# Attention's reciprocals five steps further back on VectorE

## The chip, the cores and the metric

One Trainium2 chip, all 8 of its cores. Each core runs the same program on its own sequence of 2048 tokens of width 1024; no core waits for another. The metric is the device time of the slowest core in microseconds. A core has five engines with queues of their own: TensorE (PE, its weight loads PEld), VectorE (DVE), ScalarE (ACT), GpSimd (POOL) and SyncE (SP, which issues transfers). They meet only through semaphores.

## What is computed

Two layers, each x + mixer(layernorm(x)), then x + ffn(layernorm(x)). Layer 0 is a chunked state-space mixer and a mixture of experts, layer 1 is attention and a low-rank feed-forward. The change touches layer 1's attention:

```python
qkv = (x @ Wqkv + bqkv).reshape(B, L, 3, n_heads, head_dim)
scores = jnp.einsum('bqhd,bkhd->bhqk', q, k) / math.sqrt(head_dim)
scores = scores + slopes[None, :, None, None] * bias[None, None]   # -slope * |i - j|
probs = jax.nn.softmax(scores, axis=-1)
out = jnp.einsum('bhqk,bkhd->bqhd', probs, v).reshape(B, L, D)
return out @ Wout + bout
```

Softmax's division is done last: a unit's values are summed with weights exp(score) x exp(-slope x distance), the weights' sum, the denominator, comes along as one more column of the values, and the result is multiplied by the reciprocal of the denominators.

## The kernel before

The 16 heads go in 8 pairs p, the 2048 queries in 4 blocks qc of 512. A unit is u = 4p + qc, 32 in all. A step is one tile of 128 keys of a unit, for both heads of the pair: scores 128 x 1024. Tiles whose decay makes them nothing are left out in the first pairs, so that the 32 units have 7, 10, 10, 7, 9, 13, 13, 9, 13, 16, 16, 13 steps, and from unit 12 on 16 each: 456 steps, numbered 0 to 455. `U_FIRST[u]` and `U_LAST[u]` are a unit's first and last step (U_LAST is 6, 16, 26, 33, 42, 55, 68, 77, 90 for units 0 to 8, 135 for unit 11, 151 for unit 12, then 16 more each).

A step runs through the engines so. TensorE writes the scores into pR or pG in turn (L1643). ACT takes the exponential into one of four buffers eS (L1672). DVE multiplies it by the table toep of the pair (L1689, a bf16 multiply out of SBUF). TensorE sums the values into pY, bank A with head one and its denominator in row 64 (L1658), bank B with head two (L1662), two to three steps behind the scores. Between, TensorE computes the next pair's q, k, v in small pieces (L1543, L1539), and DVE evacuates each finished block (L1555 to L1563). In the last pair there are none of these.

At a unit's end (`dve_unit_end`, an odd step right behind the last) DVE waits until pY is complete and until POOL is done with the unit before last (`u_nm`), since stA and stB have two buffers, and copies pY into stA and stB (L1708, L1709). TensorE's first value matmul of the next unit waits for these copies. From there the denominators go a long way, as they lie in one row and are wanted, inverted, on 64 rows:

- SP stores both rows to HBM (L1729, L1731), waits, loads them back spread as 128 x 8 into dent (L1734);
- DVE inverts them (L1678, `dve_inverse`), waiting for that load (`dn_ld`);
- SP waits for the reciprocal, stores it (L1738), waits, and loads it twice, broadcast to 64 rows, into invb (L1742);
- POOL multiplies stA and stB by invb into OT (L1776, L1778) and signals `u_nm`.

SP works strictly unit by unit: it is held by `rc_set` until the reciprocal is there, and only behind unit u's broadcasts does it go on to unit u+1's denominators. Where u+1 opens a pair from 1 to 6 it first issues the load of the next table (toep, 1984 KB, L1726). POOL too goes unit by unit; behind the last unit of a pair it issues the load of wq (768 KB, L1769), and behind unit 27 that of wo (1024 x 1024 weights, L1773).

Where the reciprocal stands among DVE's steps is set by one line, `R_STEP` (L292): behind the multiply (and evacuation) of step min(U_LAST[u] + 9, U_LAST[u+1] + 1). Unit 31's stands behind the loop.

Of the kernel before, what the change touches and what calls it, by code (L numbers as in the profile page):

```python
# [225 lines left out]
NSTEP = len(STEPS)  # L226
U_FIRST = {}
U_LAST = {}
# [60 lines left out]

FFN_AUX, AUXI = ffn_aux()  # L290

R_STEP = {min(U_LAST[u] + 9, U_LAST[u + 1] + 1): u for u in range(31)}  # L292


def build_program():
# [17 lines left out]
    with contextlib.ExitStack() as stack:  # L313
# [1235 lines left out]
        def dve_qkv_evac(dve, p, kind, b):  # L1549
            r = qkv_index(p, kind, b)  # L1550
            ps = pring[r % 2]
            dve.wait_ge(q_mm, r + 1)
            sl = slice(b * 512, (b + 1) * 512)
            if kind == "q":
                ins = dve.tensor_scalar(qk[:, p % 2, 0, sl], ps[:, :], bqkv[:, p:p + 1], 0.125,  # L1555
                                        ALU.add, ALU.mult)
            elif kind == "k":
                ins = dve.tensor_scalar_add(qk[:, p % 2, 1, sl], ps[:, :],
                                            bqkv[:, 8 + p:9 + p])
            elif kind == "v":  # L1560
                ins = dve.tensor_scalar_add(OT[:, p, sl], ps[:, :], bqkv[:, 16 + p:17 + p])
            else:
                ins = dve.tensor_copy(  # L1563
                    vt[:, p % 2, b * 8:(b + 1) * 8, :]
                    .rearrange("p t (x c) -> p t x c", c=64)[:, :, 0:3:2, :],
                    ps[:, :].bitcast(BF16).rearrange("p (t x c) -> p t x c", t=8, x=2))
            ins.then_inc(q_ev, 1)
# [108 lines left out]
        def dve_inverse(dve, u):  # L1676
            dve.wait_ge(dn_ld, 16 * (u + 1))
            dve.reciprocal(rct[:, u % 2, :], dent[:, u % 2, :]).then_inc(rc_set, 1)  # L1678

        def dve_attention(dve):  # L1680
            for i in range(NSTEP + 3):
                if i < NSTEP:
                    p, qc, kt, lo, hi = STEPS[i]
                    if i == U_FIRST[4 * p]:
                        dve.wait_ge(t_ld[p % 2], 16 * (p // 2 + 1))
                    dve.wait_ge(sc_ex, i + 1)
                    off = qc * 512 - kt * 128 + 1920
                    es = eS[:, i % 4, :].rearrange("p (h c) -> p h c", h=2)[:, :, lo:hi]
                    dve.tensor_tensor(es, es, toep[:, p % 2, :, off + lo:off + hi],  # L1689
                                      ALU.mult).then_inc(sc_al, 1)  # L1690
                    if i % 2 == 1 or i == NSTEP - 1:
                        for pp, kind, b, k in QKV_FILL[i - 1] * (i % 2) + QKV_FILL[i]:
                            if k == 3:
                                dve_qkv_evac(dve, pp, kind, b)
                if i in R_STEP:
                    dve_inverse(dve, R_STEP[i])
                if i % 2 == 1:
                    for j in (i - 2, i - 1):
                        if j in U_LAST.values():
                            dve_unit_end(dve, j)  # L1700
            dve_inverse(dve, 31)

        def dve_unit_end(dve, j):
            u = 4 * STEPS[j][0] + STEPS[j][1]
            dve.wait_ge(pv_mm, j + 1)
            if u >= 2:
                dve.wait_ge(u_nm, u - 1)
            dve.tensor_copy(stA[0:65, u % 2, :], pY[0:65, 0:512]).then_inc(u_ea, 1)  # L1708
            dve.tensor_copy(stB[:, u % 2, :], pY[:, 512:1024]).then_inc(u_ev, 1)  # L1709
# [248 lines left out]
        with nc.Block() as blk:  # L1958
# [18 lines left out]
            @blk.vector  # L1977
            def vector_program(dve):
                dve_layer0(dve)
                dve_experts(dve)  # L1980
                dve_apply(dve)
                dve_combine(dve)
                dve_attention(dve)
                dve_wo(dve)
                dve_ffn(dve)
# [69 lines left out]
```

## Time and profile before

| | us |
|---|---|
| median of 3 runs | 2497.61 (2496.76 to 2498.97) |
| profiled execution | 2498.37 |
| its span on the slowest core (core 1) | 2496.8 |
| spans of the 8 cores | 2472.4 to 2496.8 |
| TensorE busy | 2233.5 (89%) |
| DVE busy | 1487.7 (60%) |
| ACT busy | 960.8 (38%) |
| POOL busy | 335.3 (13%) |

A row of a timeline gives the start in us from the span's start, the duration in us, the engine, the line of the kernel, the operation, what it writes and reads, and in brackets how long its engine idled ahead of it and what ended that; "x2" are two instructions in one row. A row of the table of waits gives who waited for whom, the total in us, how often, and the longest. A transfer's row on SP or POOL is its issue, not its landing.

### The profile page before, as it was taken

The numbers are of one execution on the slowest core, as the hardware profiler recorded it, in microseconds if no ns is written. First come the engines' busy times: TensorE is split into PE (matmuls) and PEld (weight loads), VectorE is DVE, ScalarE is ACT, GpSimd is POOL, SyncE is SP. The second block draws the span as 40 slices with busy tenths as digits, with TensorE's granted clock in tenths as the row PEclk, the third lists the DMA queues.
The fourth block names the chain that finished last, engine by engine and source line by source line (L and its number), as shares of the span: only waits on it lengthen the run. The fifth ranks groups of instructions, "written<-read, shape, count | busy, mean of one in ns | idle before, by whom it ended". The sixth has DMA issues, their size and how long they took to land.

```text
span 2496.8 us, 37104 instructions; the slowest of 8 cores (2472.4 to 2496.8 us)
## 1 busy us (share of the span) xinstructions
PE 2233.5 (89%) x12272; PEld 1019.1 (41%) x12272; DVE 1487.7 (60%) x2003; ACT 960.8 (38%) x1175; POOL 335.3 (13%) x346
## 2 busy tenths in 40 slices
PE   2899997799999999999999999159899999978898
PEld 2455554354444444444444455023333333323443
DVE  5355555558675575757556533567687777767422
ACT  5455553240101101010110122155577777874665
POOL 0000000000000000000000244013121111114600
PEclk9999997899999999999999999579899999999999
DMA  5031151859999999999999555871222220124212
GB/s 157 14 56 18 22 80 20 278 136 153 147 152 154 151 154 152 153 152 152 153 151 154 172 197 191 269 259 27 64 64 60 59 60 14 47 51 115 56 51 85
DMA packets 69011, 287.25 MB, mean 115 GB/s; under 512 B 18256, under 2 KB 18528, under 8 KB 50144
## 3 DMA queue, kind: packets, MB, share of 16 engines
q0 software_dynamic: 32928, 186.97, 41.8%
q1 hardware_dynamic: 35184, 97.81, 11.6%
q8 instruction: 111, 1.82, 0.3%
q14 instruction: 68, 0.56, 0.1%
q10 hardware_dynamic: 720, 0.09, 0.0%
HBM read 395.25 MB, written 45.88 MB: 177 GB/s over the span
## 4 chain that ended last, share of the span: by engine, by line
PE 75%; DVE 7%; DMA 6%; ACT 5%; issue 4%; DVEq 2%; SPq 0%; ACTq 0%; POOL 0%; POOLq 0%
PE pR L1046 12%; PE pG L1046 12%; PE pY L1046 12%; PE pR L585 5%; PE pY L1658 4%; ACT eS L1672 3%; PE pY L1662 3%; PE pR L591 3%; PE pS L1543 2%; PE pY L1893 2%; PE pG L1643 2%; PE pT L1543 2%; PE pR L1289 2%; PE pR L1643 2%; PE pG L1289 2%
## 5 line engine op out<-in xcount | busy, mean ns | idle before, releaser
L1689 DVE TENSOR_TENSOR eS<-eS,toep 128x1024 bf16<-128x1024 bf16 (+2 forms) x456 | 341.6, 765 | 138.7 <-ACT eS L1672 135.2
L1046 PE MATMUL pY<-wout,win 128*128 128x512 bf16 x1368 | 323.7, 380 | 1.1 <-DVE xres L1011 1.1
L1046 PE MATMUL pR<-wout,win 128*128 128x512 bf16 x1368 | 323.2, 379 | 0.4 <-DVE wsel L1263 0.3
L1046 PE MATMUL pG<-wout,win 128*128 128x512 bf16 x1360 | 322.7, 381 | 0.1
L1672 ACT ACTIVATE eS<-pR 128x1024 bf16<-128x1024 f32 (+2 forms) x228 | 222.2, 975 | 127.1 <-PE pR L1643 102.7
L1672 ACT ACTIVATE eS<-pG 128x1024 bf16<-128x1024 f32 (+3 forms) x228 | 225.9, 991 | 21.3 <-PE pY L1662 16.0
L1263 DVE TENSOR_TENSOR wacc<-pG,wacc 128x1024 f32<-128x1024 f32 x128 | 156.8, 1225 | 107.2 <-PE pG L1046 106.5
L1263 DVE TENSOR_TENSOR wacc<-pY,wacc 128x1024 f32<-128x1024 f32 x128 | 156.8, 1225 | 102.6 <-PE pY L1046 102.1
L1263 DVE TENSOR_TENSOR wacc<-pR,wacc 128x1024 f32<-128x1024 f32 x128 | 156.8, 1225 | 87.2 <-PE pR L1046 85.8
L1046 PEld LDWEIGHTS pY<-wout,win 128*128 128x128 bf16 x1368 | 133.7, 98 | 162.7 <-issue 2.4
L1046 PEld LDWEIGHTS pR<-wout,win 128*128 128x128 bf16 x1368 | 133.5, 98 | 161.9 <-issue 1.3
L1046 PEld LDWEIGHTS pG<-wout,win 128*128 128x128 bf16 x1360 | 132.9, 98 | 160.9 <-issue 2.3
L1658 PE MATMUL pY<-eS,vt 128*65 128x512 bf16 (+2 forms) x456 | 174.7, 385 | 25.1 <-DVE eS L1689 13.9
L585 PE MATMUL pR<-lnT,ipw 128*128 128x512 bf16 x768 | 185.3, 387 | 0.5 <-ACT xraw L622 0.2
L1662 PE MATMUL pY<-eS,vt 128*128 128x512 bf16 (+2 forms) x456 | 168.4, 372 | 4.1 <-DVE stB L1709 3.3
L1471 POOL DMA_DIRECT2D win<-w_in x64 | 33.8, 528 | 953.2 <-PE pR L1046 353.2
L1082 ACT ACTIVATE wacc<-pR 128x1024 f32<-128x1024 f32 x22 | 22.6, 1028 | 269.3 <-PE pR L1046 269.3
L545 PE MATMUL pT<-ident,ln_tm 128*128 128x128 bf16 x256 | 25.1, 257 | 103.1 <-ACT ln_tm L537 61.0
L1643 PE MATMUL pG<-qk 64*128 64x512 bf16 (+3 forms) x456 | 86.9, 372 | 31.0 <-ACT eS L1672 30.6
L1776 POOL TENSOR_TENSOR OT<-stA,invb 64x512 bf16<-64x512 f32 x32 | 43.6, 1362 | 490.0 <-DMA invb<-inv 490.0
L585 PEld LDWEIGHTS pR<-lnT,ipw 128*128 128x128 bf16 x768 | 71.4, 99 | 82.9 <-issue 14.1
L1923 ACT ACTIVATE Hs<-pY,b 128x512 bf16<-128x512 f32 x128 | 87.5, 691 | 41.4 <-PE pY L1893 41.4
(298 smaller groups left out, 3119.0 us busy)
## 6 DMA issues: line engine op xcount, KB each, us to landing
win<-w_in POOLq DMA_DIRECT2D x64, 1024.0 KB, 10.8
wout<-w_outT POOLq DMA_DIRECT2D x64, 1024.0 KB, 16.5
toep<-toep SPq DMA_DIRECT2D x8, 1984.0 KB, 8.6
xs<-x SPq DMA_DIRECT2D x16, 512.0 KB, 5.3
xres<-x SPq DMA_DIRECT2D x4, 2048.0 KB, 32.2
mid<-xres SPq DMA_DIRECT2D x16, 512.0 KB, 3.4
yA<-ys_rows SPq DMA_DIRECT2D x16, 512.0 KB, 6.1
yB<-ys_rows SPq DMA_DIRECT2D x16, 512.0 KB, 7.4
```

The lines of the kernel that those rows point to most:

```text
L585: ins = pe.matmul(ps, ipw[:, m % 4, dt, :], lnT[:, dt, b * 512:(b + 1) * 512], start=(dt == 0), stop=(dt == ND - 1))
L591: ins = pe.matmul(ps, dg[:, m % 2, k, :], xraw[:, m % 2, b * 512 + k:b * 512 + k + 512], start=(k == 0), stop=(k == 3))
L1046: ins = pe.matmul(acc[n % 3][:, nh * 512:(nh + 1) * 512], win[c % 3][:, a, dt * 128:(dt + 1) * 128], wout[c % 3][:, a, nh * 512:(nh + 1) * ...
L1263: dve.tensor_tensor(dst, acc[n % 3][:, :], wacc[:, dt, :], ALU.add).then_inc(p_dve, 1)
L1289: ins = pe.matmul(ps[:, nh * 512:(nh + 1) * 512], xgT[:, b % 3, a, :], wsel[a][:, bass.ds(halves[nh], 512)], start=(a == 0), stop=(a == 7))
L1543: ins = pe.matmul(ps[:, :], wq[:, p % 2, a, w0:w0 + 128], lnT[:, a, b * 512:(b + 1) * 512], start=(a == 0), stop=(a == 7))
L1643: ins = pe.matmul(pS2[i % 2][:, h * 512 + lo:h * 512 + hi], qk[hb:hb + 64, p % 2, 1, kt * 128:(kt + 1) * 128], qk[hb:hb + 64, p % 2, 0, qc ...
L1658: pe.matmul(pY[0:65, lo:hi], vt[:, p % 2, kt, 0:65], eS[:, j % 4, lo:hi], start=first, stop=last, skip_group_check=True)
L1662: pe.matmul(pY[:, 512 + lo:512 + hi], vt[:, p % 2, kt, 64:192], eS[:, j % 4, 512 + lo:512 + hi], start=first, stop=last, skip_group_check= ...
L1672: act.activation(eS[:, i % 4, :].rearrange("p (h c) -> p h c", h=2)[:, :, lo:hi], pS2[i % 2][:, :].rearrange("p (h c) -> p h c", h=2)[:, : ...
L1689: dve.tensor_tensor(es, es, toep[:, p % 2, :, off + lo:off + hi], ALU.mult).then_inc(sc_al, 1)
L1923: act.activation(Hs[:, j % 4, :], pY[:, (j % 2) * 512:(j % 2) * 512 + 512], AF.Gelu_apprx_tanh, bias=b1[:, fs:fs + 1]).then_inc(v1_ge, 1)
```

## The change

Two numbers: the reciprocal of unit u stands behind step min(U_LAST[u] + 14, U_LAST[u+1] + 4). The loop gets one turn more, and an assertion sees to it that there are 31 different steps in the units' order.

```diff
--- before.py
+++ after.py
@@ -289,7 +289,8 @@
 
 FFN_AUX, AUXI = ffn_aux()
 
-R_STEP = {min(U_LAST[u] + 9, U_LAST[u + 1] + 1): u for u in range(31)}
+R_STEP = {min(U_LAST[u] + 14, U_LAST[u + 1] + 4): u for u in range(31)}
+assert len(R_STEP) == 31 and sorted(R_STEP, key=R_STEP.get) == sorted(R_STEP)
 
 
 def build_program():
@@ -1678,7 +1679,7 @@
             dve.reciprocal(rct[:, u % 2, :], dent[:, u % 2, :]).then_inc(rc_set, 1)
 
         def dve_attention(dve):
-            for i in range(NSTEP + 3):
+            for i in range(NSTEP + 4):
                 if i < NSTEP:
                     p, qc, kt, lo, hi = STEPS[i]
                     if i == U_FIRST[4 * p]:
```

Step numbers before and after: unit 0 from 15 to 20, unit 1 from 25 to 30, unit 2 from 34 to 37, unit 3 from 42 to 46, unit 4 from 51 to 56, unit 6 from 77 to 81, unit 7 from 86 to 91, unit 8 from 99 to 104, all others 5 further too. The added line shifts the line numbers behind it by one: L1689 is L1690, L1708 is L1709. In the rows below, DVE's queue in order, TENSOR_TENSOR eS<-eS,toep is the multiply of a step, TENSOR_SCALAR or COPY into qk, OT, vt an evacuation, COPY stA and stB a unit's end.

DVE around the end of unit 3, before; the reciprocal is unit 2's:

```order
L1555 TENSOR_SCALAR qk<-pS,bqkv 128x512
L1689 TENSOR_TENSOR eS<-eS,toep 128x1024 x3
L1678 RECIPROCAL rct<-dent 128x8
L1689 TENSOR_TENSOR eS<-eS,toep 128x1024
L1708 COPY stA<-pY 65x512
L1709 COPY stB<-pY 128x512
L1689 TENSOR_TENSOR eS<-eS,toep 128x1024 x2
L1555 TENSOR_SCALAR qk<-pT,bqkv 128x512
```

The same place after:

```order
L1690 TENSOR_TENSOR eS<-eS,toep 128x1024 x4
L1709 COPY stA<-pY 65x512
L1710 COPY stB<-pY 128x512
L1690 TENSOR_TENSOR eS<-eS,toep 128x1024 x2
L1556 TENSOR_SCALAR qk<-pT,bqkv 128x512
L1679 RECIPROCAL rct<-dent 128x8
L1690 TENSOR_TENSOR eS<-eS,toep 128x1024 x2
```

Unit 2's reciprocal moved from ahead of unit 3's copies to behind them.

DVE around the end of unit 8, before; the reciprocal is unit 7's:

```order
L1678 RECIPROCAL rct<-dent 128x8
L1689 TENSOR_TENSOR eS<-eS,toep 128x1024
L1689 TENSOR_TENSOR eS<-eS,toep 128x2x384
L1689 TENSOR_TENSOR eS<-eS,toep 128x2x256
L1558 TENSOR_SCALAR qk<-pT,bqkv 128x512
L1689 TENSOR_TENSOR eS<-eS,toep 128x2x128
L1689 TENSOR_TENSOR eS<-eS,toep 128x1024
L1708 COPY stA<-pY 65x512
L1709 COPY stB<-pY 128x512
```

The same place after:

```order
L1690 TENSOR_TENSOR eS<-eS,toep 128x2x384
L1690 TENSOR_TENSOR eS<-eS,toep 128x2x256
L1559 TENSOR_SCALAR qk<-pT,bqkv 128x512
L1690 TENSOR_TENSOR eS<-eS,toep 128x2x128
L1690 TENSOR_TENSOR eS<-eS,toep 128x1024
L1679 RECIPROCAL rct<-dent 128x8
L1709 COPY stA<-pY 65x512
L1710 COPY stB<-pY 128x512
```

Unit 7's reciprocal moved to right ahead of unit 8's copies, so that SP is released for unit 8's table load and denominators only there.

## Rows read from the trace of the kernel before

**Rows 1.** The head of the page of the slowest core.
```profile
span 2496.8 us, 37104 instructions; the slowest of 8 cores (2472.4 to 2496.8 us)
```

**Rows 2.** Waits from 1690 to 2295 us: total us, times, longest.
```profile
DVE rct L1678 <- DMA dent<-den: 18.4, 4, 8.3
...
PE pY L1658 <- DVE eS L1689: 13.9, 7, 8.1
...
PE pY L1658 <- DVE stA L1708: 11.2, 14, 1.4
```

**Rows 3.** The tile toep: instructions, ns min/median/max, first and last start.
```profile
L1689 DVE TENSOR_TENSOR eS<-eS,toep x456: 240/692/2830, 1691.2 to 2268.7; 128x1024 bf16<-128x1024 bf16 x137, 128x768 bf16<-128x768 bf16 x6, 128x256 bf16<-128x256 bf16 x5, 128x512 bf16<-128x512 bf16 x4
```

**Rows 4.** Timeline of DVE, reciprocals: start, us, instruction, idle before.
```profile
1726.55 0.19 DVE L1678 RECIPROCAL rct<-dent 128x8 f32<-128x8 f32 x1
...
1748.04 0.20 DVE L1678 RECIPROCAL rct<-dent 128x8 f32<-128x8 f32 x1
...
1768.33 0.20 DVE L1678 RECIPROCAL rct<-dent 128x8 f32<-128x8 f32 x1 [8.28 <-DMA dent<-den]
...
1815.56 0.19 DVE L1678 RECIPROCAL rct<-dent 128x8 f32<-128x8 f32 x1
...
1831.23 0.20 DVE L1678 RECIPROCAL rct<-dent 128x8 f32<-128x8 f32 x1 [1.10 <-DMA dent<-den]
...
2004.29 0.19 DVE L1678 RECIPROCAL rct<-dent 128x8 f32<-128x8 f32 x1
...
2225.31 0.20 DVE L1678 RECIPROCAL rct<-dent 128x8 f32<-128x8 f32 x1 [4.10 <-DMA dent<-den]
```

**Rows 5.** Timelines of SP, POOL and PE: loads beside the denominators.
```profile
1752.81 0.52 SPq L1726 DMA_DIRECT2D toep<-toep  x1
...
1760.46 0.59 POOL L1769 DMA_DIRECT2D wq<-Wqkv  x1
...
1818.48 0.53 SPq L1726 DMA_DIRECT2D toep<-toep  x1
...
2211.95 0.59 POOL L1773 DMA_DIRECT2D wo<-Wout  x1
...
2221.95 0.34 SPq L1734 DMA_DIRECT2D dent<-den  x1
...
2226.25 0.38 PE L1658 MATMUL pY<-eS,vt 128*65 128x512 bf16 x1 [1.80 <-DVE eS L1689]
```

**Rows 6.** Timelines around unit 3's end.
```profile
1734.22 1.74 POOL L1778 TENSOR_TENSOR OT<-stB,invb 64x512 bf16<-64x512 f32 x1
...
1739.03 0.69 DVE L1708 COPY stA<-pY 65x512 f32<-65x512 f32 x1 [1.07 <-PE pY L1662]
...
1740.42 0.38 PE L1658 MATMUL pY<-eS,vt 128*65 128x512 bf16 x1
```

**Rows 7.** Timelines around the ends of units 8 and 18.
```profile
1820.90 0.69 DVE L1708 COPY stA<-pY 65x512 f32<-65x512 f32 x1 [0.44 <-PE pY L1662]
...
1820.91 1.26 POOL L1776 TENSOR_TENSOR OT<-stA,invb 64x512 bf16<-64x512 f32 x1 [7.68 <-DMA invb<-inv]
...
2011.06 1.62 POOL L1778 TENSOR_TENSOR OT<-stB,invb 64x512 bf16<-64x512 f32 x1
...
2011.78 1.46 DVE L1689 TENSOR_TENSOR eS<-eS,toep 128x1024 bf16<-128x1024 bf16 x1 [0.22 <-ACT eS L1672]
...
2015.32 0.69 DVE L1708 COPY stA<-pY 65x512 f32<-65x512 f32 x1 [0.23 <-PE pY L1662]
...
2016.53 1.28 DVE L1689 TENSOR_TENSOR eS<-eS,toep 128x1024 bf16<-128x1024 bf16 x2
2017.73 0.68 DVE L1563 COPY vt<-pS 128x1024 bf16<-128x1024 bf16 x1
2018.73 0.69 DVE L1689 TENSOR_TENSOR eS<-eS,toep 128x1024 bf16<-128x1024 bf16 x1 [0.33 <-ACT eS L1672]
...
2020.47 0.38 PE L1658 MATMUL pY<-eS,vt 128*65 128x512 bf16 x1
```

## Prediction

> **What bounds the kernel now.** I first took the span of the slowest core [rows 1], then the attention stretch alone, since only there a denominator is inverted: its table of waits says what other engines lose to DVE [rows 2], and the tile row of the score multiplies says how long the stretch is [rows 3]. 456 multiplies start between 1691.2 and 2268.7 us: 577.5 us, 1.27 us a step. TensorE or, in the last pair, ScalarE with it sets that pace. DVE sets it only where TensorE waits for DVE: 13.9 us for a multiplied tile, 8.1 of it in one piece, and 11.2 us for the copy that empties pY at a unit's end [rows 2]. DVE itself waits 18.4 us in reciprocals for their denominators, in four places. Three are inside the steps: unit 4 (8.28 us), unit 8 (1.10), unit 28 (4.10) [rows 4]; the fourth (5.0 us, what is left of 18.4) is unit 31, whose reciprocal stands behind the loop in both kernels and doesn't move.
>
> **The change, part by part.** Nothing is added or removed. 31 reciprocals of 0.2 us move back: by 5 steps in most units, by 3 or 4 where the next unit is short (unit 2 from step 34 to 37, 3 from 42 to 46, 6 from 77 to 81). The longer loop (NSTEP + 4) holds no work in its last turn: 0. But each reciprocal also releases, on SP, the store of the inverse, its two broadcasts, behind them the next table load, and the next unit's denominators; and on POOL the two multiplies and then the load of wq or wo. All of that slides by some 5 x 1.27 = 6 us against the steps. I go through the places.
>
> *Unit 28.* POOL's load of wo starts at 2211.95, about a step ahead of that unit's copies; the denominators' second transfer can then be issued only at 2221.95 [rows 5]. Unit 27's reciprocal five steps later puts wo at about 2218, five steps (6 us) behind where it was. By then the denominators have had some 5 us alone for two small transfers; in the units without a load beside them both transfers fitted into nine steps with no wait at all. The wait goes, or nearly. TensorE lost 1.80 us to it directly [rows 5], and the multiplies behind it ran late; bounds 0 and -4.1, I take -2.1, near the 1.80.
>
> *Unit 4.* Both ends of this path move. From unit 3's reciprocal (1748.04) to unit 4's (1768.33) lie 20.3 us [rows 4]: inverse out, load of toep at 1752.81, the denominators behind it, wq at 1760.46 beside them [rows 5]. The 9 steps between took 20.3 - 8.3 = 12.0 us, 1.33 each. Now unit 3 stands at step 46 and unit 4 at 56: ten steps, 13.3 us, against the same 20.3 (or 18.4, if the inverse is out after the 2.9 us that unit 7 shows, 1815.56 to 1818.48, and not the 4.8 us here). So the wait stays, at 5.1 to 7.0 us: one step is won, not five. -1.3 to -3.2, I take -2.2.
>
> *Unit 8.* Here it becomes worse. Unit 7's reciprocal moves from step 86 to 91, right ahead of unit 8's own copies. The toep load used to have 3.8 us of start before unit 8's denominators came; now it is issued 2.9 us behind that reciprocal and they stand right behind it in SP's queue, as at unit 4, where toep to inverse-ready took 1768.33 - 1752.81 = 15.5 us. 2.9 + 15.5 = 18.4 us against 13 steps at the pace of steps 86 to 99, 15.67 - 1.10 = 14.6 us [rows 4]: a wait of 3.8 us for 1.10. If the transfers take only the 12.7 us from toep to ready that unit 8 shows now, it is 1.0 us. So 0 to +2.7; I take +2.2, nearer the row with the same queue order. Units 12, 16, 20 and 24 have a toep load ahead too, but 16 steps (20 us) between the two reciprocals: 0.
>
> *Ends of the short units.* The copies into stA and stB wait for POOL to be done with unit u-2. Unit 1's reciprocal starts at 1726.55, POOL is done at 1734.22 + 1.74 = 1735.96: 9.4 us. Five steps later (21.5 us for the 17 steps to 1748.04, 1.26 each) that is 1732.9 + 9.4 = 1742.3 us, and unit 3's copy wants to start at 1739.03 [rows 6]: 3.3 us late, of which 0.7 is covered, as TensorE needs the copied bank at 1740.42 and the copy ends at 1739.72. The single steps there are a little quicker than 1.26, which leaves 1.9 to 2.6. Unit 2's copy meets unit 0 within half a us: covered. Unit 2's reciprocal (step 37) then stands two multiplies behind the delayed copies, and unit 4's copy, nine steps behind unit 3's, waits again: 0 to 1.7 us. Queued behind these waits on DVE are all multiplies; TensorE waits for them and for pY. Together +1.9 to +4.3, I take +2.5. From unit 5 on the units are long enough: POOL is done 2 us or more ahead of the copies.
>
> *Ends of the long units.* POOL's two multiplies slow those of DVE: a multiply of 0.69 us takes 1.46 us beside POOL's second one (2011.78, POOL 2011.06 to 2012.68) [rows 7]. Today that falls on the last three steps ahead of a unit's end. POOL's second one started 2011.06 - 2004.29 = 6.8 us behind the reciprocal. Five steps of 1.27 us later it starts at 2017.4, with the first, some 1.3 us long, right ahead of it, from 2016.1. The copies begin at 2015.32 and read PSUM; unit 8's ran with POOL's first operation of unit 7 from its first moment (1820.91 against 1820.90) and took 0.69 us, no longer than others [rows 7]. So POOL beside the copies costs nothing. What is hit are the multiplies right behind, at 2016.53, which run back to back since DVE is behind just there. Pushed by POOL's second operation they end up to 1.2 us later (plus what POOL's first runs past the copies, 0 to 0.9, I take 0.5), then the evacuation (2017.73), then the multiply of 2018.73. DVE idled 0.33 us ahead of that one, and its tile was taken at 2020.47, 1.05 us after its end (2019.42). So a boundary costs 1.2 + 0.5 - 0.33 - 1.05 = 0.3 us in the middle, 0 where POOL starts with the copies or no evacuation stands there, 1.2 + 0.9 - 1.38 = 0.7 where it starts late; an evacuation ahead of the reciprocal makes it late in half of the units. With 16 such boundaries (ends of units 13 to 28), half at 0.7 and half at 0.1, that is 0.4 each: +6.4. Against it, the slow multiplies ahead of the ends go: TensorE's 11.2 us for the copies in 14 places are 0.8 each, of which a part was DVE coming late; -3, between 0 and -6. Net +3.4, with bounds -6 and +11.
>
> *The rule for this.* The Trainium skill (SBUF — State Buffer, Who interferes with whom) says that a DVE instruction with two SBUF inputs and a GpSimd instruction that reads SBUF exclude each other, the later one blocked for the whole of the other. The 1.46 us of rows 7 agrees: 2012.68 less 2011.78 is 0.90 blocked, 0.56 left. By that rule alone every boundary would be charged its block in full, 16 x 1.2 = 19 us; with the slack of rows 7 taken off it is the first rival below.
>
> Sum: -2.1 - 2.2 + 2.2 + 2.5 + 3.4 = +3.8 us. The profiled execution took 2498.4 (span 2496.8), 0.8 above the median of 2497.6; on the median that is **2501.4 us**, +0.15%. A measurement of this kernel can tell about 0.2% (5 us) from no change, so the forecast is "no difference", leaning slow.
>
> **Rivals.**
> *POOL against DVE behind every long end* (slower). All 16 boundaries at 0.7 us, nothing given back ahead of the ends: 11.2 for 3.4, so +11.6: 2509 us. It decides from some 0.3 us a boundary on, net of what is given back (16 x 0.3 = 4.8). For it: the multiplies at 2016.53 are back to back, DVE has no idle time there. Against: 1.05 us of slack two steps on. Chance 0.27.
> *The short units' chain* (slower): unit 3's and unit 4's copies late by 3.3 and 2.4 us with nothing covered, and unit 8 at its upper bound: 5.7 for 2.5 and 2.7 for 2.2, so 3.8 + 3.2 + 0.5 = +7.5: 2505 us. For it: the 9.4 us that POOL is done behind a reciprocal, and a unit 3 of only seven steps. Against: the 0.7 us of cover in rows 6. Chance 0.10.
> *The waits simply go* (faster): the new place lies behind every landing, TensorE gets back the 8.1 us of unit 4, 1.8 of unit 28 and 0.8 of unit 8, and POOL is neutral: -10.7: 2487 us. For it: the 8.28 us in rows 4. Against: unit 3's reciprocal moves too, and the whole queue with it. With half of that and quick ends, 2491. Chance 0.13.
> That the move does nothing at all (every place covered, 2497.6) lies within the forecast's own band.
>
> **How the numbers follow.** Forecast 0.50, slower by the two rivals 0.37, faster 0.13. The range leaves out most of the faster case and the last part of the slower: 2493 to 2509 us; it also takes in the bounds of the largest term (-6 to +11 around 3.4, partly offset by the others). Faster by over 0.2%: 0.13, within: 0.50, slower: 0.37.
>
> **What would show it.** In the table of DVE's waits for denominators: unit 28 gone, unit 4 at 5 to 7 us, unit 8 at 1 to 4, unit 31 as before. A new wait of DVE for POOL ahead of the copies of unit 3, 2 to 3 us. The long copies of multiplies (over 1.1 us) in the first steps behind a unit's end instead of the last ahead of it, and the same number of them. If unit 4's wait is gone, my reading of SP's queue is wrong; if the stretch from unit 12 to 27 grows by over 8 us, the port case is right; if it shrinks, the slow multiplies ahead of the ends were dearer than I took them.

## The result and the profile after

The changed kernel takes 2491.4 us, against 2498.7 us for the kernel before in the same rounds: a ratio of 0.9969, 95% interval 0.9956 to 0.9982. It is faster by 0.3%. The forecast was 2501.4 us and "no difference, leaning slow": the sign is the other one, and the time lies below the range given (2493 to 2509). Timed once more, the two gave 0.9965 (0.9950 to 0.9979). Some executions of every kernel fall into a slower state of the chip, so every time from here on is the median of the others, and every ratio and interval is of those alone. A ratio is not the plain quotient of the two medians and can differ from it by up to 0.0006.

The head of the page of the changed kernel; its profiled execution took 2492.2 us:

```profile
span 2490.7 us, 36874 instructions; the slowest of 8 cores (2472.5 to 2490.7 us)
```

Waits of the attention stretch on its slowest core, core 0 (total us, times, longest), which answer to [rows 2]:

```profile
PE pY L1659 <- DVE stA L1709: 15.8, 15, 6.3
...
DVE rct L1679 <- DMA dent<-den: 14.1, 3, 6.5
...
DVE stA L1709 <- POOL OT L1779: 3.8, 2, 2.5
PE pY L1659 <- DVE eS L1690: 2.9, 4, 1.3
```

DVE's waits for denominators fell from 18.4 us in four places to 14.1 in three. TensorE now waits 2.9 us for multiplied tiles where it waited 13.9, and 15.8 for the copies where it waited 11.2. Part of the wait changed its name: unit 4's reciprocal, which still waits, now stands right ahead of unit 5's copies, and the longest wait for a copy is 6.3 us. There is a new row, DVE waiting for POOL ahead of the copies.

The reciprocals of units 4, 8 and 28 (start, us, instruction, idle before), against [rows 4]:

```profile
1775.03 0.20 DVE L1679 RECIPROCAL rct<-dent 128x8 f32<-128x8 f32 x1 [6.48 <-DMA dent<-den]
...
1837.08 0.20 DVE L1679 RECIPROCAL rct<-dent 128x8 f32<-128x8 f32 x1 [1.93 <-DMA dent<-den]
...
2222.78 0.20 DVE L1679 RECIPROCAL rct<-dent 128x8 f32<-128x8 f32 x1
```

Unit 4 still waits, 6.48 us for 8.28; unit 8 waits longer, 1.93 for 1.10; unit 28 does not wait. Over the eight cores unit 4 waits 4.1 to 6.5 us (5.7 to 8.3 before), unit 8 1.7 to 4.4 (0.4 to 4.2).

Unit 3's copy and TensorE's first value matmul behind it, against [rows 6]:

```profile
1741.96 0.69 DVE L1709 COPY stA<-pY 65x512 f32<-65x512 f32 x1 [2.55 <-POOL OT L1779]
...
1742.80 0.38 PE L1659 MATMUL pY<-eS,vt 128*65 128x512 bf16 x1 [0.76 <-DVE stA L1709]
```

The copy waited for POOL and TensorE lost 0.76 us. Beside unit 28, against [rows 5]:

```profile
2211.84 0.34 SPq L1735 DMA_DIRECT2D dent<-den  x1
...
2214.24 0.59 POOL L1774 DMA_DIRECT2D wo<-Wout  x1
```

wo's load is issued 2.4 us behind the denominators' second transfer, and no longer ahead of it. The end of unit 18, against [rows 7]:

```profile
2012.49 0.69 DVE L1709 COPY stA<-pY 65x512 f32<-65x512 f32 x1 [0.47 <-PE pY L1663]
...
2012.92 1.26 POOL L1777 TENSOR_TENSOR OT<-stA,invb 64x512 bf16<-64x512 f32 x1 [15.00 <-DMA invb<-inv]
...
2013.10 0.68 DVE L1710 COPY stB<-pY 128x512 f32<-128x512 f32 x1
...
2013.70 2.72 DVE L1690 TENSOR_TENSOR eS<-eS,toep 128x1024 bf16<-128x1024 bf16 x2
...
2014.24 1.62 POOL L1779 TENSOR_TENSOR OT<-stB,invb 64x512 bf16<-64x512 f32 x1
...
2016.34 0.68 DVE L1564 COPY vt<-pS 128x1024 bf16<-128x1024 bf16 x1
2016.94 2.04 DVE L1690 TENSOR_TENSOR eS<-eS,toep 128x1024 bf16<-128x1024 bf16 x3
...
2017.76 0.38 PE L1659 MATMUL pY<-eS,vt 128*65 128x512 bf16 x1
```

POOL starts 0.43 us into the copies (forecast: 0.8). The two multiplies behind them take 2.72 us where they took 1.28. The evacuation starts 3.85 us behind the copies' start (2.41 before) and the multiply behind it 4.45 us (3.41 before), 1.04 us later. The value matmul that takes its tile runs at 2017.76, 5.27 us behind the copies' start, where it ran 5.15 us behind: 0.1 us of the 1.04. The value matmul of the next step is back in its old place, 7.08 us behind the copies' start for 7.07 before.

Over all cores, POOL starts between 0.5 us ahead of the copies and 2.7 us behind their start at the ends of units 13 to 28, in the median 0.76 behind. A core counts 12 to 15 multiplies over 1.1 us in units 13 to 27, in steps 2 to 5 of a unit; before, it was 22 to 25, most of them in steps 13 to 15. The prediction wanted the same number of them in the new place.

How long units 13 to 27 take is read from the first multiply of unit 13 and that of unit 28. Before, on the slowest core:

```profile
1893.68 0.69 DVE L1689 TENSOR_TENSOR eS<-eS,toep 128x1024 bf16<-128x1024 bf16 x1 [0.99 <-ACT eS L1672]
...
2192.00 0.69 DVE L1689 TENSOR_TENSOR eS<-eS,toep 128x1024 bf16<-128x1024 bf16 x1 [0.31 <-ACT eS L1672]
```

298.3 us. After, on the slowest core:

```profile
1891.89 0.69 DVE L1690 TENSOR_TENSOR eS<-eS,toep 128x1024 bf16<-128x1024 bf16 x1 [0.98 <-ACT eS L1673]
...
2187.97 0.69 DVE L1690 TENSOR_TENSOR eS<-eS,toep 128x1024 bf16<-128x1024 bf16 x1 [0.38 <-ACT eS L1673]
```

296.1 us. The table gives such stretches as medians over the eight cores, from the starts of the multiplies; it is the measure of the experiments too.

| us | units 0-3 | 4-7 | 8-11 | 12 | 13-27 | 28-31 | all, mean | shortest to longest core |
|---|---|---|---|---|---|---|---|---|
| before | 45.3 | 62.8 | 68.9 | 20.3 | 298.7 | 76.6 | 574.6 | 570.4 to 579.0 |
| changed | 45.4 | 64.5 | 69.4 | 20.4 | 296.1 | 73.9 | 570.2 | 568.5 to 571.9 |
| changed, timed again | 45.3 | 63.7 | 68.1 | 20.4 | 296.1 | 75.4 | 569.4 | 568.4 to 571.1 |

The short units lose some 2 us, the long ones give 2.6, the last pair 2.7. Between the two executions of the changed kernel units 4 to 11 and the last pair differ by 0.8 to 1.5 us a stretch; units 13 to 27 are steady. The metric is the slowest core, and there is more to win there than in the mean. The longest stretch of multiplies on any core was core 2's before (first and last start in the tile row):

```profile
L1689 DVE TENSOR_TENSOR eS<-eS,toep x456: 244/692/2826, 1685.4 to 2264.4; 128x1024 bf16<-128x1024 bf16 x137, 128x768 bf16<-128x768 bf16 x6, 128x256 bf16<-128x256 bf16 x5, 128x512 bf16<-128x512 bf16 x4
```

and core 5's after:

```profile
L1690 DVE TENSOR_TENSOR eS<-eS,toep x456: 272/692/2828, 1687.3 to 2259.2; 128x1024 bf16<-128x1024 bf16 x137, 128x768 bf16<-128x768 bf16 x6, 128x256 bf16<-128x256 bf16 x5, 128x512 bf16<-128x512 bf16 x4
```

579.0 and 571.9 us, 7.1 less. Before, four cores held 576.7 us or more and four 572.3 or less; after, no core is over 571.9.

### The profile page after: what moved, and what is told of

It is laid out like the page before. It is cut to its first block, busy times and chain, and to the rows that moved or that the text cites. A ratio compares the mean times of both kernels' runs of the same rounds, so it can differ in the third digit from the quotient of the medians.

```text
span 2490.7 us, 36874 instructions; the slowest of 8 cores (2472.5 to 2490.7 us)
## 1 busy us (share of the span) xinstructions
PE 2213.1 (89%) x12042; PEld 1017.7 (41%) x12272; DVE 1480.2 (59%) x2003; ACT 960.9 (39%) x1175; POOL 350.4 (14%) x346
## 4 chain that ended last, share of the span: by engine, by line
PE 74%; DVE 7%; DMA 5%; ACT 5%; issue 5%; DVEq 2%; SPq 0%; POOL 0%; another core or an unknown queue 0%; ACTq 0%; POOLq 0%
PE pR L1047 12%; PE pY L1047 12%; PE pG L1047 11%; PE pR L586 4%; ACT eS L1673 4%; PE pY L1659 4%; PE pY L1663 3%; PE pR L592 3%; PE pG L1644 2%; PE pY L1894 2%; PE pT L1544 2%; PE pS L1544 2%; PE pG L1290 2%; DMA yB<-ys_rows 2%; PE pR L1290 2%
## 5 line engine op out<-in xcount | busy, mean ns | idle before, releaser
L1690 DVE TENSOR_TENSOR eS<-eS,toep 128x1024 bf16<-128x1024 bf16 (+2 forms) x456 | 332.3, 742 | 136.9 <-ACT eS L1673 133.1
L1659 PE MATMUL pY<-eS,vt 128*65 128x512 bf16 (+2 forms) x456 | 174.2, 383 | 19.9 <-DVE stA L1709 15.8
L586 PE MATMUL pR<-lnT,ipw 128*128 128x512 bf16 x739 | 179.4, 386 | 2.6 <-ACT xcO L627 0.6
L1663 PE MATMUL pY<-eS,vt 128*128 128x512 bf16 (+2 forms) x419 | 153.9, 370 | 3.5 <-DVE stB L1710 2.7
L1777 POOL TENSOR_TENSOR OT<-stA,invb 64x512 bf16<-64x512 f32 x32 | 59.8, 1868 | 467.0 <-DMA invb<-inv 467.0
```

Of the source, the lines that this page charges most:

```text
L586: ins = pe.matmul(ps, ipw[:, m % 4, dt, :], lnT[:, dt, b * 512:(b + 1) * 512], start=(dt == 0), stop=(dt == ND - 1))
L1659: pe.matmul(pY[0:65, lo:hi], vt[:, p % 2, kt, 0:65], eS[:, j % 4, lo:hi], start=first, stop=last, skip_group_check=True)
L1663: pe.matmul(pY[:, 512 + lo:512 + hi], vt[:, p % 2, kt, 64:192], eS[:, j % 4, 512 + lo:512 + hi], start=first, stop=last, skip_group_check= ...
```

## The experiments

The theory after the result has three parts. (P) In the long units, DVE's multiplies beside POOL's were on the path ahead of a unit's end, and beside or behind the copies they are not. (W) Unit 28's wait went since wo's load moved behind the denominators. (Q) The waits at units 4 and 8 are the order in SP's queue, and neither place of the reciprocal takes them away. Rival to P: the long units gain from something else, such as transfers at other moments. Rival to Q: wq's load makes the waits.

### Only the long units

```diff
-R_STEP = {min(U_LAST[u] + 9, U_LAST[u + 1] + 1): u for u in range(31)}
+R_STEP = {min(U_LAST[u] + (14 if 12 <= u <= 26 else 9), U_LAST[u + 1] + (4 if 12 <= u <= 26 else 1)): u for u in range(31)}
```

> Only the reciprocals of units 12 to 26 move (9 to 14 steps behind the end); all others stand as before. If the gain of the long units comes from POOL's multiplies leaving the steps ahead of a unit's end and falling on the copies out of PSUM (port theory), units 13 to 27 get shorter by some 3 us in all, as in the changed kernel, and nothing else changes: about -3 us, 2496. If the gain is only that of waits for denominators that vanish (wait theory), these units hold no such wait and nothing changes, 2499. My prediction's term for these ends said +3.4.

Units 13 to 27 took 296.4 us (298.7 before, 296.1 in the changed kernel); all else stayed within the scatter of the waits at units 4, 8 and 28. In every run of the study that keeps the old place there these units took 298.4 to 299.5 us, in every one with the new place 296.1 to 296.6. First multiplies of units 13 and 28 on its slowest core:

```profile
1890.28 0.69 DVE L1689 TENSOR_TENSOR eS<-eS,toep 128x1024 bf16<-128x1024 bf16 x1 [0.98 <-ACT eS L1672]
...
2187.50 0.69 DVE L1689 TENSOR_TENSOR eS<-eS,toep 128x1024 bf16<-128x1024 bf16 x1 [0.37 <-ACT eS L1672]
```

The time was 2495.5 us for 2496.7, ratio 0.9990 (0.9967 to 1.0013): too little to tell from no change by the clock, but the units show the gain, and the sign of my term for them was wrong.

### Only unit 27

The same line with `u == 27`.

> Only unit 27's reciprocal moves. Wait theory: the wait of 2.6 to 4.1 us at unit 28 is gone, since wo's load starts behind the denominators; the last pair (units 28 to 31) gets shorter by 2 to 3 us: 2496 to 2497. Port theory adds nothing here. If the last pair keeps its length, the gain there came from the places of units 28 to 30 and not from wo.

Units 28 to 31 took 74.0 us for 76.6, as in the changed kernel (73.9); 2493.9 us for 2496.7, ratio 0.9989 (0.9977 to 1.0000). The waits for denominators, and unit 28's reciprocal without one:

```profile
DVE rct L1678 <- DMA dent<-den: 14.3, 3, 9.2
...
2219.08 0.20 DVE L1678 RECIPROCAL rct<-dent 128x8 f32<-128x8 f32 x1
```

So W holds, and the places of units 28 to 30 add nothing that shows. That it is wo's load is read from the landings. In the kernel before, unit 28's denominators landed 0.1 to 0.3 us behind wo on all eight cores, 13 to 14 us after wo was issued; here and in the changed kernel they had landed 10 us or more ahead of it. The wait was 2.6 to 4.1 us and the last pair got 2.6 back; I had taken 2.1. The gain is not sharp: the last pair took 75.4 us in the changed kernel's other execution, and 77.2 to 78.1 us in other kernels that keep unit 27's old place and all of POOL's work.

### Only the short units

The same line with `u <= 11`.

> Only units 0 to 11 move. Expected from the changed kernel's profile: unit 4 (the step counts) longer by 1.7 us through a wait of unit 3's copies for POOL, unit 9 longer by 2 through unit 8's longer wait for denominators, some of it given back at units 5, 6 and 10: between 0 and +2 us, 2499 to 2501; waits for denominators 4 to 6.5 us at unit 4 and 2 to 4 at unit 8. If the waits that shrink at unit 4 are what made the changed kernel faster, this one is faster by 2 us or more.

No gain: 2497.9 us for 2496.7, ratio 1.0006 (0.9995 to 1.0017), and the mean stretch 576.4 us for 574.6. Unit 4 is 1.7 us longer, as expected. One thing was not expected, a wait at unit 12 on all eight cores, 1.9 to 3.5 us. The row of waits for POOL, and unit 12's reciprocal:

```profile
DVE stA L1708 <- POOL OT L1778: 3.8, 2, 2.5
...
1901.38 0.20 DVE L1678 RECIPROCAL rct<-dent 128x8 f32<-128x8 f32 x1 [2.07 <-DMA dent<-den]
```

Unit 11's reciprocal, and with it a table load, had moved five steps towards unit 12's, which had stayed. With both moved the distance is 16 steps again and the changed kernel has no wait there. The places are worth something only relative to one another.

The three parts by themselves move the mean stretch by -1.5, -2.9 and +1.8 us, -2.6 in all, and the time by -0.10%, -0.11% and +0.06%. The whole change moves them by -4.4 us and -0.31%. The wait at unit 12, which only the last part has, is some of the difference; the rest lies within the intervals, and nothing shows a cause for it.

### POOL's multiplies cut to 8 columns

```diff
-                pool.tensor_tensor(OT[0:64, p, sl], stA[0:64, u % 2, :],
-                                   invb[0:64, u % 2, :], ALU.mult)
+                pool.tensor_tensor(OT[0:64, p, sl.start:sl.start + 8], stA[0:64, u % 2, 0:8],
+                                   invb[0:64, u % 2, 0:8], ALU.mult)
```

and the second one likewise, in the kernel before. The other 504 columns of each unit's output are left out, so this kernel only serves to price.

> The kernel before, with POOL's two multiplies of each unit cut from 512 to 8 columns (the rest of attention's output is not computed); places of the reciprocals as before. It prices POOL's collisions: port theory expects units 12 to 27 at least 3 us shorter in all (as in the changed kernel, or more, as no collision is left), with no multiply of DVE over 0.8 us. If the multiplies are as long as before or the units keep their length, the collision is not what the change took away. Waits for denominators at units 4, 8, 28 stay.

Units 13 to 27 took 295.7 us, and no multiply in them was over 0.74 us. First multiplies of units 13 and 28 on its slowest core:

```profile
1877.20 0.69 DVE L1689 TENSOR_TENSOR eS<-eS,toep 128x1024 bf16<-128x1024 bf16 x1 [0.98 <-ACT eS L1672]
...
2172.86 0.69 DVE L1689 TENSOR_TENSOR eS<-eS,toep 128x1024 bf16<-128x1024 bf16 x1 [0.38 <-ACT eS L1672]
```

This prices the collisions of the kernel before in these units: 298.7 - 295.7 = 3.0 us. The changed kernel, with all of POOL's work, is 0.4 us over it (296.1). So the change takes away nearly all that can be had there. The whole kernel took 2482.0 us for 2496.7 (0.9944, 0.9922 to 0.9965), since units 4 to 7 (59.3 for 62.8 us) and the last pair (74.9 for 76.6) get shorter too. There the waits for denominators did not stay as expected: 3.3 to 5.5 us at unit 4 for 5.7 to 8.3, 1.7 to 3.3 at unit 28 for 2.6 to 4.1. POOL, done sooner, issues wq and wo sooner.

### Reciprocals 16 and 6 steps behind the end

The same line with 16 (and 16) for units 12 to 26. Both kernels of this section were executed once, so only their units are compared.

> Units 12 to 26 at 16 steps behind the end instead of 9 or 14, the rest as before. POOL's two multiplies then start some 2.5 us later against the copies than in the changed kernel and fall wholly on DVE's multiplies behind the copies. If the changed kernel's place is good because the copies out of PSUM cover one of POOL's two, units 13 to 27 are longer here than there by 0.3 us or more each (20 us becomes 20.3), 4 us or more in all. If the slack behind the copies swallows both, they keep the changed kernel's lengths (19.2, 20.1, 19.25, 20.8).

Units 13 to 27 took 296.3 us: the lengths of the changed kernel, so my reading that the copies must cover one of POOL's two was wrong. The end of unit 18, both of POOL's behind the copies:

```profile
2015.21 0.69 DVE L1708 COPY stA<-pY 65x512 f32<-65x512 f32 x1 [0.47 <-PE pY L1662]
...
2018.31 1.26 POOL L1776 TENSOR_TENSOR OT<-stA,invb 64x512 bf16<-64x512 f32 x1 [17.67 <-DMA invb<-inv]
...
2018.62 3.78 DVE L1689 TENSOR_TENSOR eS<-eS,toep 128x1024 bf16<-128x1024 bf16 x3 [0.32 <-ACT eS L1672]
...
2019.63 1.62 POOL L1778 TENSOR_TENSOR OT<-stB,invb 64x512 bf16<-64x512 f32 x1
```

Three multiplies take 3.78 us where they would take 2.1, and the unit is no longer. A core counts 19 to 21 multiplies over 1.1 us in units 13 to 27 here, 12 to 15 in the changed kernel, for the same length within 0.2 us: what counts is where they fall. Then with 6 (and 6):

> Units 12 to 26 at 6 steps behind the end instead of 9, the rest as before: POOL's two multiplies then fall into the middle of the next unit (about its steps 9 to 12), where no unit ends and none begins. If a collision of POOL and DVE costs only right ahead of a unit's end, where the last values, the copies and the next unit's first value follow one another, units 13 to 27 take here what they take in the changed kernel (19.2, 20.1, 19.25, 20.8; sum about 3 us under before). If a collision costs wherever DVE has no copies out of PSUM to do, they take as much as before. A wait for denominators of up to 1 us may come up behind table loads.

299.6 us, 0.9 more than before, though runs with the old place reach 299.5. First multiplies of units 13 and 28 on its slowest core (300.2 us there):

```profile
1890.16 0.69 DVE L1689 TENSOR_TENSOR eS<-eS,toep 128x1024 bf16<-128x1024 bf16 x1 [0.98 <-ACT eS L1672]
...
2190.37 0.69 DVE L1689 TENSOR_TENSOR eS<-eS,toep 128x1024 bf16<-128x1024 bf16 x1 [0.72 <-ACT eS L1672]
```

Waits for denominators came up: 0.8 to 3.7 us at unit 12 on all cores, since its reciprocal now stands 13 steps behind unit 11's and a table load lies between, and 0.3 to 1.4 us at units 15, 16, 19, 20 and 23. They add up to 1.3 to 5.4 us a core, so they can explain much of the 3.9 us over the narrow kernel. Nine of the fifteen units hold none of these reciprocals (14, 15, 18, 19, 22, 23, 25, 26, 27). They took 178.4 us in all, 179.0 before, 176.5 in the narrow and in the changed kernel. So a collision in the middle of a unit costs too, 1.9 us in nine units where one ahead of the end costs 2.5. Of the places tried, only the steps from the copies on swallow it. So P holds for the place, and "on the path only ahead of the end" does not. Why the middle has less slack than the steps behind the copies was not tried.

### SP's table load behind the denominators

```diff
-                p = u // 4
-                if u % 4 == 0 and 1 <= p and p + 1 < NPAIR:
-                    sp.wait_ge(sc_al, U_LAST[4 * p - 1] + 1)
-                    sp.dma_start(out=toep[:, (p + 1) % 2], in_=C["toep"][p + 1]
-                                 ).then_inc(t_ld[(p + 1) % 2], 16)
...
                              ).then_inc(dn_ld, 16)
+                p = u // 4
+                if u % 4 == 0 and 1 <= p and p + 1 < NPAIR:
+                    sp.wait_ge(sc_al, U_LAST[4 * p - 1] + 1)
+                    sp.dma_start(out=toep[:, (p + 1) % 2], in_=C["toep"][p + 1]
+                                 ).then_inc(t_ld[(p + 1) % 2], 16)
```

In the kernel before:

> The kernel before, with SP's load of the next pair's table issued behind the load of that unit's denominators instead of ahead of their stores; reciprocals as before. Theory: the waits at units 4 and 8 are SP's queue order (table load ahead of the denominators) and not the reciprocal's place; both vanish or fall under 1 us, the wait at unit 28 (no table load there) stays at 3 to 4 us. About -7 us, 2491. Rival: wq's load from POOL's queue makes the wait at unit 4; then it stays over 4 us and the time is within 2 us of before.

2487.4 us for 2498.0, ratio 0.9951 (0.9927 to 0.9976). No core waits at unit 4 or 8; unit 28 waits 2.3 to 4.8 us as ever. SP's transfers of unit 4, its reciprocal, and POOL's load of wq:

```profile
1747.95 0.47 SPq L1724 DMA_DIRECT2D den<-stA  x1
...
1750.59 0.34 SPq L1729 DMA_DIRECT2D dent<-den  x1
1751.03 0.38 SPq L1735 DMA_DIRECT2D toep<-toep  x1
...
1753.67 0.59 POOL L1769 DMA_DIRECT2D wq<-Wqkv  x1
...
1755.46 0.19 DVE L1678 RECIPROCAL rct<-dent 128x8 f32<-128x8 f32 x1
```

Store, load, table, and the reciprocal 7.5 us behind the first store starts without a wait. So the order in SP's queue is enough to take both waits away, and Q holds so far. It does not clear wq: here unit 4's denominators had landed on every core before wq was issued. In the kernel before they had not. These lines are of wq's load at 1760.46 and of unit 4's load of denominators at 1762.46 in the kernel before, each with its time to landing:

```profile
L1769 POOL DMA_DIRECT2D wq<-Wqkv x1: 591/591/591, 1760.5 to 1760.5; - x1
...
DMA to landing us min/median/max: 7.6/7.6/7.6
...
L1734 SPq DMA_DIRECT2D dent<-den x1: 343/343/343, 1762.5 to 1762.5; - x1
...
DMA to landing us min/median/max: 5.8/5.8/5.8
```

The stores of these denominators were held beside the table: from the first store's issue to the load's were 7.4 to 9.0 us, for 1.5 to 2.0 where no load is near. But the load of the denominators was issued within 0.8 us of the table's landing, and it landed 0.2 us behind wq on all eight cores, after 5.4 to 6.4 us for the usual 1.6. So some 4 us of the delay at unit 4 are wq's and the rest the table's; at unit 8 too the denominators landed right behind wq. The new order gets them through ahead of both. A kernel with wq's load alone moved was not run.

Units 4 to 7 took 53.4 us for 62.8: a wait of 5.7 to 8.3 us had cost 9.4. Units 8 to 11 took 68.8 for 68.9, so unit 8's wait had cost next to nothing. In the changed kernel:

> The changed kernel with the same new order of SP's table load. If the waits of 4 to 6.5 us (unit 4) and 2 to 4 us (unit 8) that stayed in the changed kernel are SP's order, they vanish here and it takes 5 to 8 us less than the changed kernel: about 2485. The wait of unit 3's copies for POOL (2 to 2.5 us) stays. If the two gains are the same gain, it is no faster than the changed kernel, 2492.

2480.9 us for 2498.0, ratio to before 0.9925 (0.9900 to 0.9949), some 10 us under the changed kernel, more than the 5 to 8 expected. What is left are unit 31's wait and the one for POOL:

```profile
DVE rct L1679 <- DMA dent<-den: 4.9, 1, 4.9
DVE stA L1709 <- POOL OT L1779: 3.8, 2, 2.5
```

### The best of the parts

The moved table load, new places for `u >= 12` and old ones for units 0 to 11.

> New places for the reciprocals of unit 12 and later only, old ones for units 0 to 11, and the table load behind the denominators. It keeps the gain of the long units (about -3), that at unit 28 (-2 to -3), takes the waits at units 4 and 8 away, and leaves out the 1.7 us that unit 3's copies wait for POOL: 1 to 2 us under the kernel with all places new and the table load moved, about 2484. If the short units' place costs nothing, the two are equal.

The stretch took 559.6 us in the mean for 561.5 with all places new: units 4 to 7 53.9 for 57.3. Too few of its executions count for an interval; the next two runs time it again, beside the changed kernel.

> The kernel with new places from unit 12 on, old ones for units 0 to 11, and the table load behind the denominators, timed in more rounds: from its profile (attention 558 to 561 us on seven cores, 561 to 562 in the kernel with all places new) 2 to 3 us under the latter's 2481, so 2479; -0.8% against before. If the short units' place costs nothing outside the profile, 2481.

2477.7 us for 2496.3, ratio to before 0.9925 (0.9910 to 0.9941): the lowest time of the study. The head of its page and its waits:

```profile
span 2475.4 us, 37104 instructions; the slowest of 8 cores (2462.6 to 2475.4 us)
...
PE pY L1658 <- DVE stA L1708: 9.3, 13, 1.0
DVE rct L1678 <- DMA dent<-den: 5.0, 1, 5.0
```

> The changed kernel itself, in the same rounds on the same chip as the last: 6 to 8 us under before (0.3%), and 11 to 13 us over the kernel with the table load moved.

2487.6 us for 2496.3 before, 8.8 under it, and 9.9 over the best one in the same rounds (6 to 8 and 11 to 13 were expected). Between the best one and the one with all places new the ratios decide nothing (both 0.9925); 2 us of the mean stretch speak for the best one.

## Why the prediction was wrong

- *Unit 28* (-2.1): right. The wait is gone on all cores; the last pair gave 2.7 us, 1.2 in the other execution.
- *Unit 4* (wait stays at 5.1 to 7.0, -2.2): the path was right, the size was not. The queue moves with the reciprocal, and the wait measured 4.1 to 6.5 us, in the median 5.5 for 6.6. But units 5 and 6, where the reciprocal stood and stands, took 39.9 us together for 40.0: 0.1 was won, not 2.2.
- *Unit 8* (+2.2, wait 1 to 4): right in kind, measured 1.7 to 4.4 us for 0.4 to 4.2. Unit 9 is 2.1 us longer and unit 10 1.7 shorter, and units 8 to 11 together 0.5 longer, so that the term was nearer +0.5.
- *Ends of the short units* (+2.5): right. Unit 3's copy waits 2.55 us for POOL and unit 4's 1.23, and unit 4's steps take 1.7 us more. Together units 0 to 12 are 2.4 us longer, and my three terms for them gave +2.5. That is luck: two of the three were too large by some 2 us each, with opposite signs.
- *Ends of the long units* (net +3.4): this step failed. It had two parts. "Against it, the slow multiplies ahead of the ends go ... -3" was right: 3.0 us by the narrow kernel. "That is 0.4 each: +6.4" was wrong: all collisions that are left in the changed kernel cost 296.1 - 295.7 = 0.4 us, not 6.4. What the collisions do to DVE was right in kind: two multiplies took 1.44 us more (forecast 1.2 + 0.5), and at unit 18 the tile behind the evacuation came 1.04 us late and cost 0.1, which was made up a step later. The price was wrong. I charged all that goes beyond the 0.33 + 1.05 us of slack that one boundary shows, and so took half of the boundaries at 0.7. POOL was indeed late at many: over 0.9 us behind the copies' start at 41 of 128 ends. Still the units are as short as with hardly any work on POOL, and they are so with POOL some 2.5 us behind the copies' start too, in the kernel with 16 steps. So the steps behind the copies give way by more than the row at 2020.47 shows. How much they can take, and why the middle of a unit takes less, stays open.
- The table's medians add up to 2.4 - 2.6 - 2.7 = -2.9 us. The mean core won 4.4 us, the longest stretch 7.1, the span of the slowest core 6.1, and the measured time 7.3. I took every wait from one core and one execution. Before, the four cores with the longest stretches had the longest spans (2490.8 to 2496.8 us, the others 2472.4 to 2487.4), so it fits that their waits set the time. It is not shown: the slowest core after the change has 570.0 us, less than the mean.

The prediction's last line said that if units 12 to 27 shrink, the slow multiplies ahead of the ends were dearer than taken. They shrank, and those multiplies were priced right; the new place was cheaper. The full block at every boundary that the prediction reckons with beside it, 19 us, is further off still: the multiplies were held up, and 0.4 us of it reached the units. The 1.46 us that it found in agreement is 0.13 short of 0.90 blocked and a whole multiply of 0.69 behind.

Of the rivals, the faster one ("the waits simply go") had the sign but not the cause: two of its three waits stayed. Gains came from the long units' ends and unit 28. The chance of 0.13 for faster was too low because the largest term stood on one reading, with a sign that its own bounds (-6 to +11) left open.

## What to carry to other kernels

When an instruction that releases another engine's work moves, place that work on the timeline first, and take the cost of a collision from a kernel without it (here POOL cut to 8 columns) before giving it a sign. A wait that moves with the instruction, since both of its ends are in the same queue, wants another order in the queue: a table load issued behind the small transfers (0.9951) gave at least as much as moving 31 reciprocals (0.9969 and 0.9965). Before a wait is put down to one transfer, compare the landings of all that are under way. Where the metric is the slowest core, read the spread over the cores too: unit 4's wait was 5.7 to 8.3 us in one execution.

## What the runs showed of the hardware

- A bf16 multiply of DVE out of SBUF is lengthened wherever it met POOL's multiply in these kernels (two multiplies 2.72 us for 1.28, three 3.78 us for 2.1, none over 0.74 us with POOL's cut to 8 columns). POOL's took 1.62 us beside them where its shorter ones took 1.26. The copies out of PSUM beside POOL stay at 0.68 to 0.69 us (2012.49 and 2013.10 in the changed kernel, POOL 2012.92 to 2014.18).
- What such a collision costs depends on its place. In units 13 to 27 it was 3.0 us for all ahead of the ends, 0.4 us beside the copies and 0.6 us some 2.5 us behind their start.
- A transfer of 4 KB waits for large loads that are under way, also for one issued by another engine. The load of unit 4's denominators took 5.8 us beside POOL's 768 KB and landed 0.2 us behind it (1768.23 and 1768.05); from the first store to that load were 9.0 us beside SP's 1984 KB. With the table behind, first store and load were issued 2.6 us apart and the load took 1.6. The bill goes to whoever is behind: unit 4's inverse was then stored at 1755.72 and the broadcasts went out at 1762.87, 7.2 us, where nobody waited.
